# Keys and queries projected turned, in full fp32, with the landed weights as the stationary side

## The edit

Keys and queries are no longer split. Each 128 x 128 block of landed fp32 weights is the stationary side, and the 128 tokens (the context, or the normed x) are the moving side, in full fp32; a projection is 16 such matmuls, and comes out turned, so that the transposes and one of the two moves per projection are gone. The weights of keys and queries are packed by head. Keys, queries and values have a PSUM bank each. x is loaded ahead of the first keys; group 0 goes k, q, v; the 16 filler transposes after the first unit are dropped. The ring has 19 slots and the split buffers 6 instead of 8; a slot of keys or queries comes free when TensorE has used it. POOL splits nothing any more, and the order of the steps within a group is shifted.

```diff
-RAW_SLOTS = 14
-SPLIT_SLOTS = 8
+RAW_SLOTS = 19
+SPLIT_SLOTS = 6
...
-BETWEEN_FIRST = 16
...
-    order = k[:2] + [("turn_x",)] + k[2:] + q + [("turn_k", 0)] + v[:2] + [("turn_q", 0)] + v[2:] + [("scores", 0)]
+    order = k + [("turn_x",)] + q + v
     for g in range(1, NG):
         (k1, k2), (q1, q2), (v1, v2), (o1, o2) = (pair(w, g - (w == "o")) for w in "kqvo")
-        order += k1 + [("norm", g - 1)] + k2 + q1 + q2 + [("turn_p", g - 1), ("turn_k", g)]
+        if g == 1:
+            order += k1 + [("scores", 0)] + k2 + q1 + [("norm", 0)] + q2
+        else:
+            order += [("norm", g - 1)] + k1 + k2 + q1 + q2
+        order += [("turn_p", g - 1)] + v1
         if g < NG - 1:
-            order += v1 + [("heads", g - 1), ("turn_q", g)] + v2 + o1 + [("scores", g)]
+            order += [("heads", g - 1)] + v2 + [("scores", g)] + o1
             order += o2 if g < NG - 2 else []
         else:
             held, last_o = pair("o", g - 2)[1], [("o", g - 1, c, 1) for c in range(C)]
-            order += held + [("turn_q", g), ("heads", g - 1), ("scores", g)] + v1 + [("norm", g)] + v2 + last_o[:1]
+            order += [("scores", g), ("heads", g - 1)] + v2 + held + [("norm", g)] + last_o[:1]
...
+SPLIT_UNITS = [m for m, unit in enumerate(UNITS) if unit[0] in "vo"]
+SPLIT_NO = {m: n for n, m in enumerate(SPLIT_UNITS)}
+HIGHS_AHEAD, LOWS_AHEAD = ((0, 2), (12, 3), (20, 5)), ((0, 1), (12, 2), (20, 4))
...
             sp.dma_start(ct_in[:], ctx_t).then_inc(ctx_loaded, 16)
+            sp.dma_start(x_in[:], x).then_inc(x_loaded, 16)
+            sp.dma_start(ln_scale[:], ln_weight).then_inc(ln_scale_loaded, 16)
             for m, unit in enumerate(UNITS):
                 load(m)
-                if m == 0:
-                    sp.dma_start(ln_scale[:], ln_weight).then_inc(ln_scale_loaded, 16)
-                    sp.dma_start(x_in[:], x).then_inc(x_loaded, 16)
                 if unit == ("q", 0, 3, 1):
                     sp.dma_start(mask_in[:], mask).then_inc(mask_loaded, 16)
-                if unit == ("k", 1, 2, 2):
+                if unit == ("k", 1, 0, 2):
                     load_bias(0)
...
-            def move_rows(w, g):
+                wait_loaded(act, m)
+                n = SPLIT_NO[m]
+                if n >= SPLIT_SLOTS:
+                    act.wait_ge(unit_used, SPLIT_UNITS[n - SPLIT_SLOTS] + 1)
+                nc.scalar.copy(high[:, split_slot(m), columns(m)], raw[:, m % RAW_SLOTS, columns(m)]).then_inc(high_ready, 1)
+            def move_projected(w, g):
                 act.wait_ge(unit_used, LAST_UNIT_NO[w, g] + 1)
-                rows, moved = {"k": (k_rows, k_moved), "q": (q_rows, q_moved)}[w]
+                projected, bank, moved = {"k": (k_t, key_bank, k_moved), "q": (q_t, query_bank, q_moved)}[w]
                 if g:
-                    act.wait_ge(turned, 2 * g - 1 if w == "k" else 2 * g)
-                nc.scalar.copy(rows[:], project_bank(w, g)[:]).then_inc(moved, 1)
+                    act.wait_ge(scores_done, 2 * g)
+                nc.scalar.copy(projected[:], bank[:]).then_inc(moved, 1)
             def move_values(g):
                 act.wait_ge(unit_used, LAST_UNIT_NO["v", g] + 1)
                 if g >= 2:
                     act.wait_ge(heads_done, g - 1)
-                nc.scalar.copy(values[:, g % 2, :], project_bank("v", g)[:]).then_inc(v_moved, 1)
-            def move_turned(w, g):
-                act.wait_ge(turned, 2 * g + (1 if w == "k" else 2))
-                if g:
-                    act.wait_ge(scores_done, 2 * g)
-                nc.scalar.copy((k_t if w == "k" else q_t)[:], turn_bank[:]).then_inc(turned_moved, 1)
+                nc.scalar.copy(values[:, g % 2, :], value_bank[:]).then_inc(v_moved, 1)
...
             def project(w, g, b, n):
                 m = UNIT_NO[w, g, b, n]
+                wait_loaded(pe, m)
+                if b == 0 and g:
+                    pe.wait_ge(k_moved if w == "k" else q_moved, g)
+                if m == 0:
+                    pe.wait_ge(ctx_loaded, 16)
+                if w == "q" and m == UNIT_NO["q", 0, 0, 1]:
+                    pe.wait_ge(xt_first_ready, 1)
+                    pe.wait_ge(xt_last_ready, 1)
+                bank, rows_t = (key_bank, ct_in) if w == "k" else (query_bank, xt)
+                for j, block in enumerate(raw_blocks(m), b):
+                    for c in range(C):
+                        last = nc.tensor.matmul(bank[:, head(j)], block[:, c * DH:(c + 1) * DH], rows_t[:, c, :], start=(c == 0),
+                                                stop=(c == C - 1))
+                last.then_inc(unit_used, 1)
+            def project_values(g, b, n):
+                m = UNIT_NO["v", g, b, n]
                 wait_split(pe, m)
-                if b == 0 and PROJECT_NO[w, g] >= 2:
-                    last_w, last_g = PROJECTS[PROJECT_NO[w, g] - 2]
-                    pe.wait_ge(moved[last_w], last_g + 1)
-                if m == 0:
+                if b == 0 and g:
+                    pe.wait_ge(v_moved, g)
+                if b == 0 and g == 0:
                     pe.wait_ge(ctx_low_ready, 1)
-                if w == "q" and g == 0 and b % 2 == 0:
-                    pe.wait_ge(xt_low_ready, b // 2 + 1)
-                rows_high, rows_low = (xt_high, xt_low) if w == "q" else (ct_high, ct_low)
                 for c, (w_high, w_low) in enumerate(split_blocks(m), b):
-                    nc.tensor.matmul(project_bank(w, g)[:], rows_high[:, c, :], w_high, start=(c == 0), stop=False)
-                    nc.tensor.matmul(project_bank(w, g)[:], rows_high[:, c, :], w_low, start=False, stop=False)
-                    last = nc.tensor.matmul(project_bank(w, g)[:], rows_low[:, c, :], w_high, start=False, stop=(c == C - 1))
+                    nc.tensor.matmul(value_bank[:], ct_high[:, c, :], w_high, start=(c == 0), stop=False)
+                    nc.tensor.matmul(value_bank[:], ct_high[:, c, :], w_low, start=False, stop=False)
+                    last = nc.tensor.matmul(value_bank[:], ct_low[:, c, :], w_high, start=False, stop=(c == C - 1))
                 last.then_inc(unit_used, 1)
             def output
...
-            def turn(w, g):
-                pe.wait_ge(moved[w], g + 1)
-                if w == "q" or g:
-                    pe.wait_ge(turned_moved, 2 * g + (w == "q"))
-                else:
-                    pe.wait_ge(xt_low_ready, 1)
-                for j in range(GH):
-                    last = nc.tensor.transpose(turn_bank[:, head(j)], (k_rows if w == "k" else q_rows)[:, head(j)], ident[:])
-                last.then_inc(turned, 1)
...
             def scores(g):
-                pe.wait_ge(turned_moved, 2 * g + 2)
+                pe.wait_ge(k_moved, g + 1)
+                pe.wait_ge(q_moved, g + 1)
...
-                    if step == STEPS[0]:
-                        for n in range(BETWEEN_FIRST):
-                            nc.tensor.transpose(turn_bank[:, 0:S], ident[:], ident[:])
...
-    by_group = [a.reshape(NG, COLS, C, P).transpose(0, 2, 3, 1) for a in (wk, wq, wv)]
-    by_group.append(wo.reshape(D, NG, GH, DH).transpose(1, 2, 3, 0))
-    blocks = np.stack(by_group).reshape(len(by_group), NG, C // 2, 2, P, COLS)
-    return blocks.transpose(0, 1, 2, 4, 3, 5).reshape(len(by_group), NG, C // 2, P, UNIT)
+    by_head = [a.reshape(NG, GH, DH, C, P).transpose(0, 1, 4, 3, 2) for a in (wk, wq)]
+    by_part = [wv.reshape(NG, COLS, C, P).transpose(0, 2, 3, 1), wo.reshape(D, NG, GH, DH).transpose(1, 2, 3, 0)]
+    blocks = np.stack([a.reshape(NG, C // 2, 2, P, COLS) for a in by_head + by_part])
```

More of the change, by code:

```diff
@@ L117, in reach @@
         return n + max(a for m, a in stages if m <= n) + 1
-    return range(reach(n - 1) if n else 0, min(reach(n), len(UNITS)))
+    return [m for m in range(reach(n - 1) if n else 0, min(reach(n), len(UNITS))) if m in SPLIT_NO]
 def highs_at(n):
@@ L166, in build @@
         warm = sb("warm", [P, 3])
-        project_banks, score_banks = [psum(f"project_bank{i}") for i in range(2)], [psum(f"score_bank{i}") for i in range(2)]
-        turn_bank, probs_bank = psum("turn_bank"), psum("probs_bank")
-        heads_bank, out_bank = psum("heads_bank"), psum("out_bank")
+        key_bank, query_bank, value_bank = psum("key_bank"), psum("query_bank"), psum("value_bank")
+        score_banks = [psum(f"score_bank{i}") for i in range(2)]
+        probs_bank, heads_bank, out_bank = psum("probs_bank"), psum("heads_bank"), psum("out_bank")
         slot_loaded = [sem(f"slot_loaded{i}") for i in range(RAW_SLOTS)]
@@ L205, in columns, with raw_blocks, split_slot, wait_loaded @@
             return slice(0, UNITS[m][3] * COLS)
+        def raw_blocks(m):
+            return [raw[:, m % RAW_SLOTS, i * COLS:(i + 1) * COLS] for i in range(UNITS[m][3])]
+        def split_slot(m):
+            return SPLIT_NO[m] % SPLIT_SLOTS
         def split_blocks(m):
```

(100 more changed lines are left out.)

26 lines of the change are left out of this document (7 added, 19 removed).

## The computation

```python
x = x + xattn(layernorm(x), ctx, mask, bias, ln_weight, w_q, w_k, w_v, w_out)
x = x + ffn(layernorm(x), route_w, A, Bw)

# xattn: x (8,128,512), ctx (8,128,512), H = 32 heads of DH = 128, weights (4096,512)
h = rmsnorm(hidden, ln_weight)
q, k, v = h @ w_q.T, ctx @ w_k.T, ctx @ w_v.T          # per head 128 x 128
score = softmax(where(mask, q k^T + bias, -inf)); score = where(mask, score, 0)
out = hidden + (score @ v).reshape(128, 4096) @ w_out.T
# ffn: the best of 8 experts per token, LoRA of rank 16
logits = x @ route_w.T;  best = top1(logits)
out = (onehot(best) * logit * (x @ A.T)) @ Bw
```

## The kernel as it stood

| what | value |
|---|---|
| median of 3 runs | 141.1 us (140.82 to 142.02) |
| the profiled execution | 141.39 us; span of its slowest core 139.4 us, the others from 137.6 |
| granted TensorE clock, mean | 0.995 to 1.000 on all cores |
| busy: TensorE, VectorE, ScalarE | 130.1 us (93%), 117.7 us (84%), 105.9 us (76%) |
| low passes (VectorE, L485) | 70, 80.4 us |
| high passes (ScalarE, L349) | 64, 59.4 us |
| filler transposes after the first unit (L772) | 16, 1.9 us |
| data read from HBM | 36.73 MB; 283 to 352 GB/s from slice 4 to 33 of 40, hardly any after 118 us |
| TensorE's waits, longest | 1.0 us for k_t, 0.7 us for heads_low, 0.5 us each for q_t, x_norm and probs |

### Its profile

One profiled execution on the slowest core, in us unless ns is written; L12 is line 12 of the kernel. 1 busy time (PEld: TensorE's weight loads), 2 busy tenths in 40 slices (PEclk: granted clock), 3 DMA queues, 4 the chain that ended last, 5 costly groups with the idle time before them and its releaser, 6 DMA issues.

```text
span 139.4 us, 2215 instructions; the slowest of 8 cores (137.6 to 139.4 us)
## 1 busy us (share of the span) xinstructions
PE 130.1 (93%) x705; PEld 108.2 (78%) x705; DVE 117.7 (84%) x240; ACT 105.9 (76%) x203; POOL 18.0 (13%) x28
## 2 busy tenths in 40 slices
PE   5998898989999999999999799999999997999882
PEld 5985486758887988798889588888888885978871
DVE  0188779999979997999799998999798899599673
ACT  4268988798897789888888939988989695586240
POOL 3012304120030002100200030001900140000000
PEclk9999999999999999999999999999999999999999
DMA  5799999999999999999999999999999994000002
GB/s 96 184 314 288 336 340 303 346 348 332 334 324 337 329 283 319 316 352 328 353 326 341 295 358 346 326 290 300 339 336 349 310 334 160 9 0 0 0 5 75
DMA packets 12827, 37.14 MB, mean 266 GB/s; under 512 B 1680, under 2 KB 2064, under 8 KB 12816
## 3 DMA queue, kind: packets, MB, share of 16 engines
q1 hardware_dynamic: 12672, 36.94, 81.7%
q10 hardware_dynamic: 144, 0.07, 0.2%
HBM read 36.73 MB, written 0.26 MB: 265 GB/s over the span
## 4 chain that ended last, share of the span: by engine, by line
DVE 40%; DMA 26%; ACT 12%; PE 12%; issue 7%; SPq 0%; DVEq 0%; ACTq 0%
DVE low L485 27%; DMA raw<-in_weights 26%; ACT probs L377 6%; ACT high L349 5%; DVE probs L506 2%; DVE high L479 2%; DVE heads_low L511 2%; PE heads_bank L755 1%; PE turn_bank L806 1%; DVE factor L502 1%; PE heads_bank L802 1%; PE project_bank L688 1%; DVE small L531 1%; PE project_bank L693 1%; PE project_bank L689 1%
## 5 line engine op out<-in xcount | busy, mean ns | idle before, releaser
L485 DVE TENSOR_TENSOR low<-raw,high 128x1024 fp32r<-128x1024 f32 (+1 forms) x70 | 80.4, 1180 | 8.0 <-ACT high L349 7.7
L349 ACT CAST high<-raw 128x1024 fp32r<-128x1024 f32 (+1 forms) x64 | 59.4, 952 | 10.6 <-DMA raw<-in_weights 10.4
L656 PE MATMUL project_bank<-high,ct_high 128*128 128x512 f32 x64 | 26.8, 419 | 0.1
L658 PE MATMUL project_bank<-high,ct_low 128*128 128x512 f32 x64 | 25.1, 393 | 0.0
L657 PE MATMUL project_bank<-low,ct_high 128*128 128x512 f32 x64 | 25.0, 391 | 0.0
L293 POOL TENSOR_TENSOR probs<-bias_in,mask_add 128x512 f32<-128x512 f32 x8 | 11.7, 1458 | 82.0 <-DMA bias_in<-in_bias 82.0
L377 ACT ACTIVATE probs<-probs,neg_max 128x128 f32<-128x128 f32 x32 | 12.5, 391 | 6.8 <-DVE neg_max L496 6.8
L658 PEld LDWEIGHTS project_bank<-high,ct_low 128*128 128x128 f32 x64 | 12.0, 188 | 2.7
L656 PEld LDWEIGHTS project_bank<-high,ct_high 128*128 128x128 f32 x64 | 12.0, 188 | 2.4 <-DVE low L485 0.5
L656 PE MATMUL project_bank<-high,xt_high 128*128 128x512 f32 x32 | 13.1, 410 | 0.8 <-DVE xt_low L552 0.4
L657 PEld LDWEIGHTS project_bank<-low,ct_high 128*128 128x128 f32 x64 | 12.1, 189 | 1.9
(11 more groups left out here) (127 smaller groups left out, 186.2 us busy)
## 6 DMA issues: line engine op xcount, KB each, us to landing
raw<-in_weights SPq DMA_DIRECT2D x56, 512.0 KB, 18.1
raw<-in_weights SPq DMA_DIRECT2D x16, 256.0 KB, 7.6
bias_in<-in_bias SPq DMA_DIRECT2D x8, 256.0 KB, 17.5
router_sb<-in_router SPq DMA_DIRECT2D x1, 272.0 KB, 17.6
ct_in<-in_ctx_t SPq DMA_DIRECT2D x1, 256.0 KB, 3.4
x_in<-in_x SPq DMA_DIRECT2D x1, 256.0 KB, 5.4
lora_sb<-in_lora_b SPq DMA_DIRECT2D x1, 256.0 KB, 18.6
out<-y SPq DMA_DIRECT2D x1, 128.0 KB, 1.8
```

The lines of the kernel that those rows point to most:

```text
L349: nc.scalar.copy(high[:, m % SPLIT_SLOTS, columns(m)], raw[:, m % RAW_SLOTS, columns(m)]).then_inc(act_high, 1)
L485: nc.vector.tensor_tensor(low[:, n, cols], raw[:, m % RAW_SLOTS, cols], high[:, n, cols].bitcast(F32), ALU.subtract).then_inc(dve_low, 1)
L656: nc.tensor.matmul(project_bank(w, g)[:], rows_high[:, c, :], w_high, start=(c == 0), stop=False)
L658: last = nc.tensor.matmul(project_bank(w, g)[:], rows_low[:, c, :], w_high, start=False, stop=(c == C - 1))
```

## A guess before measuring

The prediction took TensorE to bound the change's stretch. From 141.1 us it added 5.5 for projections and took off 2.4 at the start and 2.0 of later waits, giving 142.2 us, range 139.2 to 145.0.

## Timing with the edit

Slower: a run takes 3.3% more time than it did.

The kernel after is slower. Its four executions took 146.12, 161.63, 146.33 and 161.39 us; before it was 140.82 to 142.36 us. The comparison gives a ratio of 1.0328, with a 95% interval of 1.0217 to 1.0440, and uses the first and third execution alone: in the two others one pair of cores (2 and 3, then 0 and 1) ran at a mean granted clock of 0.83 and took 159 to 160 us, while the other cores took 142 to 144 us. In a second measurement it was the same: 145.39, 145.92, 161.54 and 161.32 us, ratio 1.0322 (1.0290 to 1.0354). The cause of the 3.3% is sought on cores at full clock; why pairs fall to the low clock is a question of its own, which stays open.

The account below looks back on a forecast made before the run.

Parts of the forecast that it names:

- TensorE bounds the stretch, and the halved splitting is no time won.: From 50 to 70 us TensorE is busy 20.00 of 20 us, VectorE 18.14; 80.4 us less VectorE splitting is not itself won.
- The price of the sixteen matmuls: Key and query projections: 3.55 us each against some 3.15 before, some 5.5 us more over the fourteen of groups 1 to 7.
- The hope of the other side: Sixteen fp32 matmuls in a row take 0.20 us each, giving 137.4 us; faster by over 1% had chance 0.2.
- The start gives back 2.4 us.: Group 0: without key and query splits or 16 fillers, TensorE ends k, q, v near 20 us, 2.4 us won.
- "Data do not pace it.": Per group: 4.45 MB at 326 GB/s take 13.7 us, while TensorE needs over 14.
- TensorE's later waits give back 2.0 us.: After the start: waits for moved keys, probabilities and heads come to 2.2 us, of which 2.0 us go.
- The sum.: Whole kernel: 141.1 + 5.5 - 2.4 - 2.0 = 142.2 us.
- The warning in the prediction: fp32 matmuls: weight loads for every pass could make it slower than 0.11 us, each 0.01 us per pass costing 4.5 us.

## Looking back

### Why the prediction was wrong

Predicted were 142.2 us (139.2 to 145.0), most likely no change; measured were 146.1 us at full clock, 3.3% slower, and 161.5 us in half of the executions.

The main cause of the 3.3% is TensorE's added time. A key or query projection is sixteen full fp32 matmuls of 128 columns, 0.223 us each, 3.57 us in all, in place of twelve fp32r matmuls of 512 columns (2.72 us) and four transposes (0.43 us). That is 0.42 us more, and a group has two. In the middle of the kernel TensorE is busy 20.00 of 20 us before and after, and a group in which it waits for nothing went from 14.06 to 14.91 us. Over the fourteen projections of groups 1 to 7 it is 5.9 us; the median span of the cores grew by 4.2 to 4.3. With 28 of the 224 fp32 matmuls of groups 1 to 7 left out, which makes a projection as long as before, cores at full clock took 138.2 us in the median: 142.6 with them, 138.3 in the kernel before.

- **TensorE bounds the stretch, and the halved splitting is no time won.** Right. VectorE went from 117.7 to 73.0 us of work and ScalarE from 105.9 to 75.0, and the groups became longer.
- **The price of the sixteen matmuls, 3.55 us read from four heads' products.** Right: 3.57 us, and 5.9 us more in all where 5.5 were forecast. The hope of the other side, that a long fp32 stream runs at 0.20 us a matmul, did not come true: it is 0.223 in the long stream too. The Trainium skill, page "FP8 and Floating Point Precision", section TensorE Precision Notes, says that true fp32 takes four passes through the array. The trace agrees in cost: 128 fp32 columns take 0.223 us, about what 512 fp32r columns take (0.228).
- **The start gives back 2.4 us.** This step failed: 0.9 us came. TensorE itself did win about what was forecast. On core 1 it was ready to turn group 0's probabilities at 28.87 us in place of 29.35, though it had by then done 1.7 us more of matmuls for group 1's keys and queries, so 2.2 us were won up to there. But then it waited 1.66 us where it had waited 0.46, and on other cores up to 2.83: the probabilities are normed on VectorE behind the split of group 1's first values, and these land at 27.35 us on core 0. The weights come hardly faster in the new kernel for being wanted sooner (363 GB/s from 26 to 30 us on core 1, 345 before). In the median, group 0's probabilities are turned at 30.5 us, 29.7 before. That data and not the order of one engine hold it is shown by two runs. With the norm of the probabilities moved ahead on VectorE the wait went on to the next step but one, and the median span stayed at 142.6 us. With 768 KB less to land ahead of group 1 as well it fell to 140.5. A third agrees: with 16 filler transposes (1.6 us) put into group 0, group 1's scores came at 34.65 us, where they had come at 34.69.
- **"Data do not pace it."** Wrong for the start, where it was applied without being looked at. The rate was compared with a group's need in steady state (13.7 us against over 14), where it holds; but a TensorE that starts earlier first has to catch up with a stream that comes no earlier.
- **TensorE's later waits give back 2.0 us.** This failed as well: 0.7 us came in the median. From group 0's to group 6's turned probabilities 1.4 us of old waits are gone. But ahead of group 7's probabilities a wait of 0.85 us for VectorE is new, on every core, so that the transposes of group 7 that are gone (0.87 us) win only 0.2. Part of the forecast was also read from one core: the longest wait (1.0 us for moved keys in group 7) was on core 1, the slowest, and five of the eight cores had none there.
- **The sum.** 5.5 more and 4.4 back were forecast, 1.1 in all. In the profiled executions the median span grew by 4.2 us: 5.9 more and 1.6 back. The time of the execution grew by 4.7 (141.39 to 146.12); the other 0.5 is that the slowest core of the kernel after lies further from the median.
- **Which core ends last.** Not considered. The mean clock of core 0 is 0.987: after its wait of 2.83 us the granted clock was 0.67 from 30 to 34 us, and group 1 took 16.4 us there against 14.95 on core 1. With a start that was 1.0 us later as well, that made it the last core, at 144.3 us. In all four executions of the first measurement the slowest core outside the pairs at 0.83 has such a mean, 0.987 or 0.988.
- **The clock at the start.** Not considered either, and the largest number of all: pairs of cores at a mean clock of 0.83 take 159 us. What brings it on is not shown, and the sum of terms at full clock has no place for it. The warning in the prediction, of a pass slower than 0.11 us, named another reason and did not name this size.

### What to carry to other kernels

Before work is moved from VectorE and ScalarE to TensorE, see which of them has no gap. Here a full fp32 matmul of 128 columns cost as much as an fp32r one of 512 (0.223 and 0.228 us). So three fp32r products, twelve matmuls of 512 moving columns, were cheaper than one fp32 product, sixteen of 128, by 0.85 us, and the four transposes that the second form saves are worth only 0.43. A start that is made quicker on the engines is worth only what the landing of data behind it allows: add up the bytes up to the next group before counting it. Before counting work as taken off at the end, look for what the last group's softmax will wait for. And look at the granted clock of every core, over several executions, since one that adds 12% to the span on a pair of cores can come and go.

### What the runs showed of the hardware

- **A third clock level, on pairs of cores.** In 4 of 8 executions of the kernel after one or two pairs of cores (0 and 1, 2 and 3, 4 and 5, or 6 and 7) had a mean granted clock of 0.83 and spans of 159 to 160 us, against 142.6. None of these was profiled. In the profiled executions of four close variants (the norm moved; filler transposes ahead of group 0's turned probabilities; two matmuls fewer per projection; less data ahead of group 1), 18 cores fell to 0.81 between 12 and 14 us, both cores of a pair each time, and stayed there to the end. Core 4 of the kernel with group 0's norm moved ahead:

```profile
12.00:13.00 1.00, 0.15 (x1) 0.18 (x2) 0.61 (x2) 0.69 (x3) 0.00 (x0) 1.00 1.19 267
13.00:14.00 1.00, 1.00 (x9) 1.00 (x10) 0.00 (x0) 0.00 (x0) 0.00 (x0) 0.85 0.71 231
14.00:16.00 2.00, 2.00 (x17) 2.00 (x17) 0.04 (x1) 0.67 (x2) 0.00 (x0) 0.81 1.02 334
```

  TensorE was busy nearly throughout from 8 to 12 us, rested 0.85 us, and went on with the queries. 0.81 lies between the two levels of 1.2 and 2.4 GHz (0.50 and 1.00). The Trainium skill, page "TensorE: Matmul & The Clock Gate", Part 1, describes a peak-current limiter that takes a whole die to 13/16 of the clock. The level agrees (0.81), but here it took pairs: in that execution cores 0, 1, 4 and 5 were low and 2, 3, 6 and 7 were not, so each die had one pair of either kind.
- **In the profiled executions it was decided at the start.** No core that was past 20 us at full clock fell to 0.81 later in them, though each then worked seven more groups with dense fp32. (With two matmuls fewer per projection some pairs of other executions had means of 0.84 to 0.86, which may be later falls; their course in time was not recorded.) With a thinned group 0 (four in place of sixteen matmuls per key and query projection) no pair fell in four executions, but its cores were at 0.50 for a part of the start. With 16 filler transposes put back none fell in four either. The kernel before shows none in 18. That the unbroken fp32 stream of group 0 is the trigger fits this and is not shown: the numbers are small, and how often it comes differed by chip. On one it was 19 of 19 executions of the four variants, on another 2 of 4 of the kernel after, and up to 13 us TensorE has the same work in these five kernels.
- **A wait may cost more than its length.** Idle stretches of 2.03 us (before group 0's keys at 9.4 us, on core 3 of a run whose only edit, filler transposes ahead of group 0's turned probabilities, comes later) and of 2.83 and 1.96 us (cores 0 and 5 of the kernel after, before group 0's turned probabilities) were followed by a granted clock of 0.50 for some 3 us; on core 0 that made group 1 longer by 1.45 us (16.4 against 14.95). The length of the wait alone does not decide it: cores 2 and 6 of the kernel after waited 2.16 and 2.17 us at the same place and kept 1.00.
